# Cross-attention block on eight cores: V in three passes, the softmax inverse spread by Vector, V1, Q2 and Q3 ahead of the unit loop

**Profile.** How to read it: one execution, slowest core, us unless ns; L and a number is a source line. 1 busy time by engine, 2 the same in 40 slices (tenths; PEclk the granted TensorE clock), 3 DMA queues, 4 the chain that set the end, 5 groups by cost and what they waited for, 6 DMA issues and landing times.

```text
span 113.1 us, 2192 instructions; the slowest of 8 cores (112.0 to 113.1 us)
## 1 busy us (share of the span) xinstructions
PE 102.8 (91%) x775; PEld 80.3 (71%) x775; DVE 57.4 (51%) x167; ACT 65.7 (58%) x186; POOL 31.7 (28%) x32
## 2 busy tenths in 40 slices
PE   6995997989999998989969869999999999999980
PEld 6973874458548655665546749999999999999860
DVE  0004873528244875579561788888554444211360
ACT  5000541725509699999978539999666666322200
POOL 3000400026000013400102433999974444400000
PEclk9999999999999999999999999999999999999999
DMA  2989999999999999100000000820000000000014
GB/s 83 218 192 347 283 344 349 227 329 372 335 330 316 304 321 343 67 0 0 0 6 0 0 0 12 195 78 0 3 0 0 0 3 6 0 0 0 0 39 146
DMA packets 7788, 14.84 MB, mean 131 GB/s; under 512 B 994, under 2 KB 1250, under 8 KB 7650
## 3 DMA queue, kind: packets, MB, share of 16 engines
q1 hardware_dynamic: 7778, 14.71, 42.2%
HBM read 14.18 MB, written 0.52 MB: 130 GB/s over the span
## 4 chain that ended last, share of the span: by engine, by line
PE 64%; ACT 14%; DMA 7%; DVE 5%; issue 4%; SPq 2%; POOL 0%; ACTq 0%; DVEq 0%
ACT probs L324 8%; DMA wk_sb<-wk 7%; PE psum L663 6%; PE psum L675 6%; PE psum L800 6%; PE psum L802 6%; PE psum L801 6%; PE psum L632 6%; PE psum L633 6%; PE psum L634 6%; PE psum L648 3%; PE psum L782 3%; PE psum L694 2%; ACT probs_t L331 2%; PE psum L750 2%
## 5 line engine op out<-in xcount | busy, mean ns | idle before, releaser
L282 POOL TENSOR_TENSOR w_proj_lo<-w_proj_raw,w_proj_hi 128x512 fp32r<-128x512 f32 x15 | 21.6, 1455 | 29.6 <-ACT w_proj_hi L371 29.6
L324 ACT ACTIVATE probs<-probs,negmax 128x256 f32<-128x256 f32 x32 | 15.9, 497 | 7.9 <-DVE negmax L475 7.6
L380 ACT ACTIVATE h_hi<-psum,cols 128x256 fp32r<-128x256 f32 (+1 forms) x19 | 8.5, 447 | 13.4 <-PE psum L634 12.4
L513 DVE TENSOR_TENSOR h_lo<-psum,h_hi 128x256 fp32r<-128x256 f32 (+1 forms) x19 | 7.1, 380 | 17.9 <-ACT psum L381 17.5
L633 PE MATMUL psum<-y_lo,w_fc_hi 128*128 128x256 f32 x52 | 14.6, 282 | 0.0
L632 PE MATMUL psum<-y_hi,w_fc_hi 128*128 128x256 f32 x52 | 14.6, 281 | 0.0
L634 PE MATMUL psum<-y_hi,w_fc_lo 128*128 128x256 f32 x52 | 14.5, 279 | 0.0
L800 PE MATMUL psum<-w_proj_hi,h_hi 128*128 128x512 f32 x30 | 12.1, 403 | 0.4 <-DVE h_lo L513 0.4
L475 DVE CUSTOM_DVE_ANT_0 probs<-psum,mask_row 128x256 f32<-128x256 f32 x32 | 11.6, 420 | 1.1 <-PE psum L694 1.1
L520 DVE TENSOR_TENSOR w_fc_lo<-w_fc_raw,w_fc_hi 128x512 fp32r<-128x512 f32 x12 | 11.0, 915 | 1.8 <-ACT w_fc_hi L371 0.8
L802 PE MATMUL psum<-w_proj_hi,h_lo 128*128 128x512 f32 x30 | 11.8, 394 | 0.0
(11 more groups left out here) (84 smaller groups left out, 183.1 us busy)
## 6 DMA issues: line engine op xcount, KB each, us to landing
w_fc_raw<-fc SPq DMA_DIRECT2D x16, 256.0 KB, 11.6
w_proj_raw<-proj SPq DMA_DIRECT2D x16, 256.0 KB, 11.0
wk_sb<-wk SPq DMA_DIRECT2D x4, 256.0 KB, 6.3
wq_sb<-wq SPq DMA_DIRECT2D x4, 256.0 KB, 8.6
wv_sb<-wv SPq DMA_DIRECT2D x4, 256.0 KB, 8.7
wc_sb<-wc SPq DMA_DIRECT2D x1, 1024.0 KB, 11.9
ctx_sb<-ctx_t SPq DMA_DIRECT2D x2, 256.0 KB, 3.9
res<-x SPq DMA_DIRECT2D x2, 256.0 KB, 7.3
```

Of the source, the lines that this page charges most:

```text
L282: pool.tensor_tensor(lo[:], raw[:], hi[:].bitcast(fp32), ALU.subtract).then_inc(s["tile_low_pool"], 1)
L324: act.activation(probs[:, u % 2, hh, :], probs[:, u % 2, hh, :], ACT.Exp, bias=negmax[:, u % 2, hh:hh + 1], scale=-1.0, accum_out=sums[:, ...
```

**Old kernel.**

| what | before |
|---|---|
| time, median of 3 | 114.84 us |
| the profiled execution's own time | 114.9 us |
| its span on the slowest core (cores 112.0 to 113.1) | 113.1 us |
| TensorE busy | 102.8 us (91%) |
| Scalar busy | 65.7 us (58%) |
| Vector busy | 57.4 us (51%) |
| GpSimd busy | 31.7 us (28%) |
| chain that ended last: TensorE, Scalar, DMA, Vector, issue | 64%, 14%, 7%, 5%, 4% |
| scores of units 2 to 7 begin on TensorE at | 32.47, 36.96, 39.52, 43.15, 46.84, 50.51 us |
| Vector adds the projection to the second half (`hidden(1)`) at | 62.40 us |
| transposes of the second half of y begin at | 66.43 us |

**Reference program.**

```python
# per core: x and ctx are 256 x 512, 16 heads of 32, inner width 2048
q = layer_norm(x, ln1_w, ln1_b) @ q_w + q_b
k = ctx @ k_w + k_b
v = ctx @ v_w + v_b
scores = q @ k.T / sqrt(32)                 # per head, masked
attn = softmax(scores)
hidden = (attn @ v) @ cproj_w + cproj_b + x
y = layer_norm(hidden, ln2_w, ln2_b)
out = hidden + gelu(y @ fc_w + fc_b) @ proj_w + proj_b
```

**Change tried.** V is made in three passes from split context and split V weights: Scalar makes the high parts, Vector the low part of the context, GpSimd the low part of the weights. V's bias becomes a row that is added where V is copied out of PSUM, and is loaded by its own DMA. Vector spreads the inverse sums right after the reciprocal, TensorE transposes them into the upper half of bank 0 in a step of its own ahead of the transposes of the probabilities, Scalar copies them, and Vector multiplies them with probabilities times values straight into the attention output. The rest of V for the second token tile, Q2 and Q3 stand ahead of the unit loop. `project_c` uses one bank for both halves and starts one turn earlier. The load of the Gelu table stands behind the first part of y instead of inside the last turn. The additions of the last bias on GpSimd wait for both halves of y. OWN falls from 23 to 19 tiles, as the split V weights take room.

```diff
...
 LARGE = 3.0e38
...
 READY = 2 * EARLY
-OWN = 23
+OWN = 19
 def build(nc, x, ctx_t, mask, cols_in, rows_in, wq, wk, wv, wc, fc, proj, out):
...
-        wv_sb = sb("wv_sb", [P, KT, D], fp32, w_at[2])
...
+        wv_sb, wv_lo = [sb(n, [P, KT, D], t, w_at[2]) for n, t in (("wv_sb", fp32), ("wv_lo", fp32r))]
+        wv_hi = sb("wv_hi", [P, KT, D], fp32r, w_at[3])
...
         ACC = 4
-        PV_BANK = [6] * (UNITS - 1) + [4]
+        PV_BANK = 6
+        INV_BANK = 0
...
-        C_BANK = (7, 3)
-        PT_BANKS = [(4, 5)] * (UNITS - 1) + [(0, 1)]
-        Y_BANKS = ((2, 7), (7, 6))
...
+        C_BANK = 7
+        PT_BANKS = (4, 5)
+        Y_BANKS = ((2, 3), (7, 6))
...
                 sp.dma_start(wq_sb[:, g], wq[g]).then_inc(wq_loaded[g], 16)
...
             load_ctx(0)
...
             for k in range(KT):
...
             load_wq(1)
...
+                sp.dma_start(rows[:, 0:1, :], rows_in[:, 0:1, :].to_broadcast([P, 1, D])).then_inc(s["v_row_loaded"], 16)
             load_wq(2)
...
-                sp.dma_start(rows[:, :, :], rows_in.to_broadcast([P, 2, D])).then_inc(s["rows_loaded"], 16)
+                sp.dma_start(rows[:, 1:3, :], rows_in[:, 1:3, :].to_broadcast([P, 2, D])).then_inc(s["rows_loaded"], 16)
             for j, (kind, i) in enumerate(STREAM):
...
                 pool.tensor_tensor(rstd[:, t:t + 1], var_eps[:, t:t + 1], mhalf[:, 0:1], ALU.pow).then_inc(s["ln1_rstd"], 1)
+            for k in range(KT):
+                pool.wait_ge(s["wv_split_hi"], k + 1)
+                pool.tensor_tensor(wv_lo[:, k], wv_sb[:, k], wv_hi[:, k].bitcast(fp32), ALU.subtract).then_inc(s["wv_split_lo"], 1)
             def tile_low(j):
...
             def add_proj_bias(t):
-                pool.wait_ge(s["y_normed"], t + 1)
+                pool.wait_ge(s["y_normed"], QT)
                 pool.tensor_tensor(res[:, t, :], res[:, t, :], p_bias, ALU.add).then_inc(s["pb_added"], 1)
...
             ln2_rstd(1)
-            add_proj_bias(0)
             for j in range(READY, len(STREAM)):
...
                 if j == READY + 3:
+                    add_proj_bias(0)
+                if j == READY + 7:
                     add_proj_bias(1)
...
                 act.activation(probs_t[:, u % 2, 2 * pair:2 * pair + 2],
...
-            def spread_inverse(u):
-                act.wait_ge(s["sums_inverted"], u + 1)
-                need(act, "pv_mm", u - 1)
-                act.activation(inv_wide[:, u % 2], inv_sum[:, u % 2, :].rearrange("p (h o) -> p h o", o=1).to_broadcast([P, GH, HD]),
-                               ACT.Copy).then_inc(s["inv_spread"], 1)
             def copy_inverse(u):
-                act.wait_ge(s["pv_mm"], u + 1)
-                need(act, "att_scaled", u)
-                act.activation(inv_t[:, :], psum[:, PV_BANK[u], P:2 * P], ACT.Copy).then_inc(s["inv_copied"], 1)
-            def attention_out(u):
...
-                act.wait_ge(s["att_scaled"], u + 1)
-                act.activation(att[:, t, g, :], psum[:, PV_BANK[u], 0:P], ACT.Identity,
-                               bias=cols[:, VB + g:VB + g + 1]).then_inc(s["att_made"], 1)
+                act.wait_ge(s["inv_tr"], u + 1)
+                need(act, "att_made", u - 1)
+                act.activation(inv_t[:, u % 2, :], psum[:, INV_BANK, LK:LK + P], ACT.Copy).then_inc(s["inv_copied"], 1)
             def affine_y(t):
...
                 biased_high(q_hi, Q_BANK[g], "q_split_hi", "q_mm", g, QB)
+            def ctx_high(n):
+                act.wait_ge(ctx_loaded[n], 16)
+                act.activation(ctx_hi[:, 2 * n:2 * n + 2, :], ctx_sb[:, 2 * n:2 * n + 2, :], ACT.Copy).then_inc(s["ctx_split_hi"], 1)
+            def wv_high(k):
+                act.wait_ge(wv_loaded[k], 16)
+                act.activation(wv_hi[:, k], wv_sb[:, k], ACT.Copy).then_inc(s["wv_split_hi"], 1)
+            ctx_high(0)
+            ctx_high(1)
             act.wait_ge(s["cols_loaded"], 16)
...
             ins.then_inc(s["x_aff_act"], 1)
+            wv_high(0)
             k_high(3)
+            wv_high(1)
+            wv_high(2)
+            wv_high(3)
             q_high(0)
             exps(0, range(GH))
-            spread_inverse(0)
             q_high(1)
...
             copy_probs_t(0, 0)
-            spread_inverse(1)
+            copy_inverse(0)
             q_high(2)
+            q_high(3)
             for u in range(1, UNITS - 1):
-                exps(u + 1, range(0, 3))
-                copy_inverse(u - 1)
-                exps(u + 1, range(3, GH))
-                attention_out(u - 1)
-                if u == 1:
-                    q_high(3)
-                if u == UNITS - 2:
-                    act.activation(act_scratch[:, :], ident[:, 0:1], ACT.Gelu_apprx_tanh)
-                spread_inverse(u + 1)
+                exps(u + 1, range(GH))
+                copy_inverse(u)
                 copy_probs_t(u, 0)
...
                     tile_high(EARLY + u - 2)
-            copy_probs_t(UNITS - 2, 1)
             copy_probs_t(UNITS - 1, 0)
-            copy_inverse(UNITS - 2)
-            attention_out(UNITS - 2)
+            copy_inverse(UNITS - 1)
             affine_y(0)
-            copy_inverse(UNITS - 1)
-            attention_out(UNITS - 1)
+            act.activation(act_scratch[:, :], ident[:, 0:1], ACT.Gelu_apprx_tanh)
             for j in range(EARLY + 2, READY):
...
                 need(dve, "pv_mm", u - 1)
...
             def invert_sums(u):
                 dve.wait_ge(s["probs_made"], u * GH + GH)
-                need(dve, "inv_spread", u - 1)
+                need(dve, "inv_tr", u - 1)
                 dve.reciprocal(inv_sum[:, u % 2, :], sums[:, u % 2, :]).then_inc(s["sums_inverted"], 1)
+                dve.wait_ge(s["sums_inverted"], u + 1)
+                dve.tensor_copy(inv_wide[:, u % 2], inv_sum[:, u % 2, :].rearrange("p (h o) -> p h o", o=1).to_broadcast([P, GH, HD])).then_inc(s["inv_spread"], 1)
             def scale_attention(u):
...
+                dve.wait_ge(s["pv_mm"], u + 1)
                 dve.wait_ge(s["inv_copied"], u + 1)
-                dve.tensor_tensor(bank, bank, inv_t[:, :], ALU.mult).then_inc(s["att_scaled"], 1)
+                dve.tensor_tensor(att[:, t, g, :], psum[:, PV_BANK, 0:P], inv_t[:, u % 2, :], ALU.mult).then_inc(s["att_made"], 1)
             def hidden(t):
...
                 dve.wait_ge(s["cb_added"], QT)
-                dve.tensor_tensor(res[:, t, :], psum[:, C_BANK[t], :], res[:, t, :], ALU.add).then_inc(s["hidden_made"], 1)
+                dve.tensor_tensor(res[:, t, :], psum[:, C_BANK, :], res[:, t, :], ALU.add).then_inc(s["hidden_made"], 1)
             def y_stats(t):
...
                 dve.wait_ge(s["v_mm"], t + 1)
-                dve.tensor_copy(values[:, t, :], psum[:, V_BANK, :]).then_inc(s["v_copied"], 1)
+                dve.wait_ge(s["v_row_loaded"], 16)
+                dve.tensor_tensor(values[:, t, :], psum[:, V_BANK, :], v_bias, ALU.add).then_inc(s["v_copied"], 1)
+            for n in range(2):
+                half = slice(2 * n, 2 * n + 2)
+                dve.wait_ge(s["ctx_split_hi"], n + 1)
+                dve.tensor_tensor(ctx_lo[:, half, :], ctx_sb[:, half, :], ctx_hi[:, half, :].bitcast(fp32),
+                                  ALU.subtract).then_inc(s["ctx_split_lo"], 1)
             for t in range(QT):
...
             invert_sums(0)
+            q_low(1)
             copy_values(0)
-            q_low(1)
             scores_out(1)
             copy_probs_t(0)
+            copy_values(1)
+            q_low(2)
+            q_low(3)
             invert_sums(1)
-            q_low(2)
-            copy_values(1)
             for u in range(1, UNITS - 1):
                 scores_out(u + 1)
+                scale_attention(u - 1)
+                if u == UNITS - 3:
+                    hidden(0)
                 if u == UNITS - 2:
-                    hidden(0)
-                scale_attention(u - 1)
+                    y_stats(0)
+                    layer_moments(0, "ln2")
                 invert_sums(u + 1)
-                if u == 1:
-                    q_low(3)
-                if u < UNITS - 2:
-                    copy_probs_t(u)
-            y_stats(0)
-            layer_moments(0, "ln2")
+                copy_probs_t(u)
+            norm_y_out(0)
             copy_probs_t(UNITS - 1)
-            norm_y_out(0)
             scale_attention(UNITS - 2)
...
                 ins.then_inc(s["q_mm"], 1)
-            def project_v(t):
+            def project_v(t, ks=range(KT)):
...
                     pe.wait_ge(s["v_copied"], t)
-                for k in range(KT):
-                    pe.wait_ge(wv_loaded[k], 16)
-                    ins = nc.tensor.matmul(psum[:, V_BANK, :], ctx_sb[:, k, cut], wv_sb[:, k], start=(k == 0), stop=(k == KT - 1))
-                ins.then_inc(s["v_mm"], 1)
+                pe.wait_ge(s["ctx_split_lo"], 2)
+                for k in ks:
+                    pe.wait_ge(s["wv_split_lo"], k + 1)
```

(137 more changed lines are left out.)

**Outcome.** Faster: a run takes 2.8% less time than it did.

The changed kernel took 111.78 us (median of 4, 111.25 to 113.21), the kernel before 114.82 us. The ratio is 0.972, interval 0.9689 to 0.9751, so it is about 3.2 us faster. The profiled execution, of 113.21 us, is left out of the ratio, since its core 2 waited 2.06 us for a weight at the start; the other three have a median of 111.61 us.

What follows compares the result with a forecast made beforehand. Bounds: TensorE before the loop, Scalar in units 2 to 5 (about 3.65 us), a chain through all engines behind, TensorE in the MLP stream. Gains: 3.75 us plus 0.9 us, 4.65 us, less 0.25 us for waits: 110.4 us, range 109.2 to 112.2.

Steps and rivals of the forecast that it cites:

- the Gelu table load: Behind the loop: the table load of 1.21 us leaves the path, entered in the sum as 1.2 us.
- the MLP product ahead of the last projection: Behind the loop: the first MLP product, 0.89 us, no longer stands ahead of the last projection; entered as 0.9 us.
- the normalisation beside GpSimd's addition: Behind the loop: normalising the second half, 1.50 us beside the addition, should take 0.54 us; entered as 0.95 us.
- Scalar's attention outputs: Behind the loop: the two attention outputs on Scalar add about 0.7 us of gain.
- V in three passes: Ahead of the loop: twelve passes at 0.23 us replace 3.45 us a token tile; two tiles give about 1.4 us.
- a late start of unit 2 behind Q3: Ahead of the loop: Q3's 1.92 us moves there and delays unit 2, a deduction given without its own figure.
- 0.9 us in all: Up to unit 7: V's gain and the turns' gain, less unit 2's late start, bring its scores about 0.9 us earlier.
- 0.2 us a turn: In the loop: gain per turn after Scalar loses the attention output and the spread, about 0.55 us of its pace.
- The forecast's floor of 3.45 us: In the loop: shortest possible turn, with about 0.75 us scores, 0.46 us to the first exponential, 0.25 us copy.
- The strongest way to slower: In the loop: waits and GpSimd stretching Vector's spread make six turns take 4.3 us, giving 115.4 us; chance of slower 0.04.

**Why the prediction was right, and where it missed.**

**Main cause.** The kernel got about 3.2 us faster (ratio 0.972) because the chain behind the attention loop became shorter: the load of the Gelu table, the first MLP product and a stretched normalisation no longer stand on it. From the scores of the last unit to the transposes of the second half of y it took 15.93 us before and 12.34 us after, 3.6 us less, by the medians of the eight cores. The forecast was 110.4 us, range 109.2 to 112.2, which is 4.4 us faster. Direction and range held. Of the 4.4 us the median core got 4.0 (the median span of all cores whose granted clock did not fall went from 112.55 to 108.6 us), and the slowest core, which is what is timed, about 3.2.

**Behind the loop: right in the three terms that were tried.** Forecast were 1.2 us for the Gelu table load, 0.9 us for the MLP product ahead of the last projection, 0.95 us for the normalisation beside GpSimd's addition and 0.7 us for Scalar's attention outputs, 3.75 us in all, and 3.6 us were measured.
- With the table load put back alone the kernel took 113.17 us, 1.3 us more by the ratios, and TensorE stood idle 1.35 us for it. The page ScalarE: Activation LUTs of the Trainium skill, section What ACT_TABLE_LOAD costs, gives about 1.28 us for the load and 1.38 us for a drain. The trace agrees on the load, 1.28 us, but shows no such drain, as the next activation follows 0.02 us behind it.
- With the product and the early addition put back together it took 113.53 us, 1.8 us more, and by the medians of the cores 0.88 us lie in the step of each. The normalisation took 1.49 us beside the addition and 0.55 us without it. The Trainium skill, VectorE: DVE Perf Modes, Mode 2×_2P, says that a single-source fp32 operation can read through both SBUF read ports, and the section Two Vector instructions with no wait between them that the second interface is shared with GpSimd. The two durations agree with that.
- The attention outputs weren't tried alone, and neither was the output projection's start one turn earlier. About 0.5 us of the 3.6 are left for them and the rest, where 0.7 us was forecast.

**Ahead of the loop: V right in kind and too high, one gain not foreseen.** V in three passes was put at 1.4 us. With plain fp32 products for V the scores of unit 2 came 1.05 us later and the median core took 109.6 in place of 108.6 us. The forecast also named a late start of unit 2 behind Q3, but gave no figure for it. Its own sum up to unit 7, 1.4 us for V and 0.2 us in each of five turns against 0.9 us in all, leaves about 1.5 us for that start. With Q3 alone put back into the first turn the scores of unit 2 came 1.0 us earlier and those of unit 7 0.7 us; the kernel took 110.15 us (ratio 0.9606) and the median core 107.7 us, 0.9 us less. The forecast had no term for TensorE's two waits of 0.56 us for Scalar's high part of Q, ahead of the scores of units 0 and 1. A piece of V now stands in each, and both are gone. This 1.1 us is read from the traces and wasn't tried alone. Together the scores of unit 2 came 1.03 us earlier.

**In the loop: wrong.** The step that failed is "0.2 us a turn". From the scores of unit 2 to those of unit 7 five turns took 18.05 us before and 18.59 us after: 0.5 us lost where 1.0 us was to be won. Before, the turn from unit 3 to unit 4 took only 2.56 us; the forecast took the pace of the later turns, 3.65 us, for all. After, the first turn takes 4.2 us, since Vector reaches the scores of unit 2 only behind its part of Q3, and each later one 3.58 us. The forecast's floor of 3.45 us was 0.13 us too low. Its links are there in the trace: scores 0.73 us, 0.47 us to the first exponential, 1.98 us of exponentials. But from the start of the inverse's copy to the next scores it takes 0.40 us, not the 0.25 us of the copy alone. Scalar lost 0.66 us of work a turn and waits instead, as the next scores wait for the inverse copied behind the last exponential, and the row maxima for Vector's inverse, spread and copy. Both come at the same time in the trace, so which one alone sets the 3.58 us is open.

In all 0.5 us was won up to unit 7 and 0.9 us forecast. That these two are so near is partly luck: the waits that nobody had counted made up for most of what the loop lost.

**On the clock: not foreseen.** A core without a fall gained 4.0 us, the metric 3.2 us. With Q3 ahead of the loop TensorE stands idle for 0.74 and 1.08 us before the scores of unit 3. On some cores the granted clock then went to 0.50 of full speed, its lower level, until about 38 us, and the core that shows it lost 1.3 us in that turn. The clock fell on 9 of 32 cores, not the same ones each time, and the slowest core of each execution was one of them. Only the two falls of the profiled execution can be placed: one behind these gaps, the other earlier, behind a 2.06 us wait for a weight. With the two gaps filled by six long products no core of 32 fell and the kernel took 111.08 us (ratio 0.9674 against 0.972, about 0.5 us, with intervals that overlap), while the median core stayed at 108.75 us. The Trainium skill, TensorE: Matmul & The Clock Gate, section What's actually happening, names two levels, 1.2 and 2.4 GHz, set by how busy the array has been. The windows show these two levels, 1.00 with a busy TensorE and 0.50 behind the gaps, but other cores of the same execution had the same gaps and stayed at 1.00.

**The strongest way to slower** was six turns of 4.3 us, with Vector's spread of the inverse stretched by GpSimd. In the timelines of a core without a fall the spread took 0.23 us in every turn, at times when GpSimd had no work, and the turns behind the first took about 3.58 us. So it didn't happen, and whether GpSimd would stretch the spread wasn't seen.

**What to carry to other kernels.**

Price the chain between two busy stages link by link, from the rows: here that sum came out within 0.2 us, while the loop needed every turn's length, not the pace of the later ones, and each hand-over between two engines. Work moved ahead of a loop isn't free: it delays the first turn, and the hole it used to fill stays open. When the slowest of eight cores is timed, compare the median core as well as the slowest, since a gap that lets the clock of one core fall can eat a gain that every other core has.

**What the runs showed of the hardware.**

- Behind two gaps of 0.74 and 1.08 us the granted clock fell on some cores and not on others of the same execution: 9 of 32 in the changed kernel, 6 of 32 with the table load put back, 6 of 32 with the MLP product and the early addition put back, 3 of 32 with plain fp32 products for V, none of 32 in each of the three kernels without the gaps (filled with short products, filled with long ones, Q3 back in the first turn), none of 112 in the kernel before. In the profiled executions six falls can be placed, and five of them lie between 34 and 40 us, behind the gaps.
- 24 short products added to the program left the spans short but lengthened the time outside the span from 1.8 us to 2.0 to 3.2 us. Six long ones in the same places did not (1.8 us). The cause wasn't sought.
- Fewer falls can hide a slower kernel: plain fp32 products for V made the median core 1.0 us slower and the time only 0.25 us.
